# Key planes laid out for transfers and matmuls of 128 rows, and stores in groups of four tiles

## What was changed

Stores of key planes and values go out for four tiles at a time (`GT = 4`); context loads stay at two (`LG`). The planes are kept in two DRAM tensors: `kA_d` holds the first two planes with row (head dimension, plane), so that a pair's 64 dimensions make 128 rows; `kB_d` holds the third plane, range by range, so that each row's range can be read as two halves, again 128 rows. The score of a bank is now one matmul of 128 rows by 128 columns over `kA` and one or two over the halves in `kB`, with queries laid out to match (zeros where the other head or half is). The absolute value on ScalarE and the maximum on VectorE for each tile become one reduction over four tiles on VectorE. To make room, the scaled keys are made in place, the first remainder has one buffer, and some tiles of other stages move into a shared area. Not shown: those moves, and the semaphores and counts that follow.

```diff
-        self.kT3_d = nc.dram_tensor("kT3_d", [D, 3, KEYS], BF16, kind="Internal").ap()
+        self.kA_d = nc.dram_tensor("kA_d", [D, 2, KEYS], BF16, kind="Internal").ap()
+        self.kB_d = nc.dram_tensor("kB_d", [D * KEYS], BF16, kind="Internal").ap()
         self.v_d = nc.dram_tensor("v_d", [NP, P, KT, 2 * HD], F32, kind="Internal").ap()
...
+def plane_three(env, k):
+
+    k0 = k // KeyValueLoads.RANGE * KeyValueLoads.RANGE
+    w = min(KeyValueLoads.RANGE, KEYS - k0)
+    return env.kB_d[k0 * D:(k0 + w) * D].rearrange("(h k) -> h k", k=w), k - k0
...
-    GT = 2
+    LG, GT = 2, 4
     LAG, AHEAD = 2, 2
     FIRST = 3
     EVENTS = KT + LAG
     SPLITS, RAW = 3, 3
-    GROUPS = -(-KT // GT)
+    LOADS, GROUPS = -(-KT // LG), -(-KT // GT)
...
-        self.raw = [sb(f"ctxT{i}", [P, ND, GT * P]) for i in range(self.RAW)]
+        self.raw = [sb(f"ctxT{i}", [P, ND, LG * P]) for i in range(self.RAW)]
         self.c_hi, self.c_lo = ([sb(f"ctxT_{n}{i}", [P, ND, P], F32R) for i in range(self.SPLITS)] for n in ("hi", "lo"))
         self.w_hi, self.w_lo, self.bkv = sb("w_hi", [P, ND, 2 * D], F32R), sb("w_lo", [P, ND, 2 * D], F32R), sb("bias", [P, 2 * D])
         self.k3 = sb("k3", [P, 2, 3, ND, GT * P], BF16)
-        self.kn, self.kd = [sb(f"kn{i}", [P, D]) for i in range(2)], [sb(f"kd{i}", [P, D]) for i in range(2)]
+        self.kn = [sb(f"kn{i}", [P, D]) for i in range(3)]
         self.ks = [sb(f"ks{i}", [P, 2, H]) for i in range(2)]
-        self.r1 = [sb(f"r1{i}", [P, ND, P]) for i in range(2)]
+        self.r1 = sb("r1", [P, ND, P])
         self.vt = [sb(f"values{i}", [P, NP, GT, 2 * HD]) for i in range(2)]
-        self.vacc, self.vabs = env.vmax, [sb(f"vabs{i}", [P, D]) for i in range(2)]
+        self.vacc, self.vtop = env.vmax, sb("vtop", [P, D])
...
-        w, i, k0 = self.width(g), g % self.RAW, g * self.GT * P
+        w, i, k0 = sum(self.rows(t) for t in self.loaded_with(g)), g % self.RAW, g * self.LG * P
         if g >= self.RAW:
-            sp.wait_ge(self.lo_made, self.group(g - self.RAW)[-1] + 1)
+            sp.wait_ge(self.lo_made, self.loaded_with(g - self.RAW)[-1] + 1)
         sp.dma_start(self.raw[i][:, :, 0:w], self.env.ins["ctxT"].rearrange("(c p) k -> p c k", p=P)[:, :, k0:k0 + w]).then_inc(self.raw_loaded[i], 16)
...
+        if j % LG == 0 and j // LG + self.RAW < self.LOADS:
+            self.load(sp, j // LG + self.RAW)
         if j < KT and j == self.group(j // GT)[-1]:
             g = j // GT
...
             sp.wait_ge(self.lo_ready, t + 1)
+            k0, w = g * GT * P, self.width(g)
+            third, at = plane_three(self.env, k0)
             for a in range(3):
-                sp.dma_start(kT3_d[:, a, :].rearrange("(g p) k -> p g k", p=P)[:, :, g * GT * P:g * GT * P + self.width(g)],
-                             self.k3[:, g % 2, a, :, 0:self.width(g)]).then_inc(self.k_stored[g % 2], 16)
+                dst = self.env.kA_d[:, a, k0:k0 + w] if a < 2 else third[:, at:at + w]
+                sp.dma_start(dst.rearrange("(g p) k -> p g k", p=P), self.k3[:, g % 2, a, :, 0:w]).then_inc(self.k_stored[g % 2], 16)
...
-                last = nc.tensor.transpose(self.kTbank[:, g * P:g * P + n], self.kd[t % 2][0:n, g * P:(g + 1) * P], ident[0:n, 0:n])
+                last = nc.tensor.transpose(self.kTbank[:, g * P:g * P + n], self.kn[t % 3][0:n, g * P:(g + 1) * P], ident[0:n, 0:n])
...
-        t = j - 1
-        if 0 <= t < KT:
-            g, n = t // self.GT, self.rows(t)
-            act.wait_ge(self.v_ready, t + 1)
-            if t >= 2:
-                act.wait_ge(self.v_maxed, t)
-            nc.scalar.activation(self.vabs[t % 2][0:n, :].rearrange("p (a d) -> p a d", a=NP), self.vt[g % 2][0:n, :, t % self.GT, :], ACT.Abs
-                                 ).then_inc(self.vabs_ready, 1)
...
-            nc.scalar.copy(self.k3[:, g % 2, 1, :, self.in_group(t)], self.r1[t % 2][:, :, 0:n]).then_inc(self.mid_ready, 1)
+            nc.scalar.copy(self.k3[:, g % 2, 1, :, self.in_group(t)], self.r1[:, :, 0:n]).then_inc(self.mid_ready, 1)
...
+            heads = self.kn[j % 3][0:n, :].rearrange("p (h d) -> p h d", h=H)
             pool.wait_ge(self.kn_ready, j + 1)
-            if j >= 2:
-                pool.wait_ge(self.kT_full, j - 1)
-            nc.gpsimd.tensor_tensor(self.kd[j % 2][0:n, :].rearrange("p (h d) -> p h d", h=H), self.kn[j % 2][0:n, :].rearrange("p (h d) -> p h d", h=H),
-                                    repeat(self.ks[j % 2][0:n, 0, :].rearrange("p (h a) -> p h a", a=1), 2, HD), ALU.mult).then_inc(self.kd_ready, 1)
+            nc.gpsimd.tensor_tensor(heads, heads, repeat(self.ks[j % 2][0:n, 0, :].rearrange("p (h a) -> p h a", a=1), 2, HD), ALU.mult).then_inc(self.kd_ready, 1)
...
-        t = j - 2
-        if 0 <= t < KT:
-
-            n = self.rows(t)
-            dve.wait_ge(self.vabs_ready, t + 1)
-            dve.wait_ge(self.v_maxed, t + 1)
-            nc.vector.tensor_tensor(self.vacc[0:n, :], self.vacc[0:n, :], self.vabs[t % 2][0:n, :], ALU.max).then_inc(self.v_maxed, 1)
+        t = j - 1
+        if 0 <= t < KT and t == self.group(t // self.GT)[-1]:
+
+            g, n, k = t // self.GT, self.rows(t), len(self.group(t // self.GT))
+            dve.wait_ge(self.v_ready, t + 1)
+            dve.wait_ge(self.v_maxed, g + 1)
+            top, acc = self.vtop[0:n, :], self.vacc[0:n, :]
+            st(nc.vector.tensor_reduce(top.rearrange("p (a d) -> p a d", a=NP), self.vt[g % 2][0:n, :, 0:k, :].rearrange("p a t d -> p a d t"), X, ALU.max,
+                                       apply_absolute_value=True))
+            nc.vector.tensor_tensor(acc, acc, top, ALU.max).then_inc(self.v_maxed, 1)
         if j < KT:
-            n, kn = self.rows(j), self.kn[j % 2]
+            n, kn = self.rows(j), self.kn[j % 3]
             dve.wait_ge(self.k_full, j + 1)
             if j >= 2:
                 dve.wait_ge(self.kd_ready, j - 1)
+            if j >= 3:
+                dve.wait_ge(self.kT_full, j - 2)
             nc.vector.tensor_tensor(kn[0:n, :], self.kbank[j % 2][0:n, :], self.bkv[0:n, 0:D], ALU.add).then_inc(self.k_used, 1)
...
-            if t >= 2:
-                dve.wait_ge(self.lo_ready, t - 1)
+            if t >= 1:
+                dve.wait_ge(self.lo_ready, t)
             src = self.kTbank.rearrange("p (g k) -> p g k", g=ND)[:, :, 0:n]
-            nc.vector.tensor_tensor(self.r1[t % 2][:, :, 0:n], src, self.k3[:, (t // self.GT) % 2, 0, :, self.in_group(t)], ALU.subtract).then_inc(self.r1_ready, 1)
+            nc.vector.tensor_tensor(self.r1[:, :, 0:n], src, self.k3[:, (t // self.GT) % 2, 0, :, self.in_group(t)], ALU.subtract).then_inc(self.r1_ready, 1)
...
-                dve.wait_ge(self.vabs_ready, j - self.GT)
+                dve.wait_ge(self.v_maxed, g)
...
-        q3 = sb("q3", [C, H, P], BF16)
+        q3 = sb("q3", [P, 3, NP, P], BF16)
...
-                dst = qT_ps.bitcast(BF16)
-                for h in range(H):
-                    last = nc.tensor.transpose(dst[:, h * C:(h + 1) * C], q3[:, h], env.identb[0:C, 0:C])
-                last.then_inc(qT_full, 1)
+                for i in range(3):
+                    dst = env.bank[5 + i].bitcast(BF16)
+                    for p in range(NP):
+                        last = nc.tensor.transpose(dst[:, p * P:(p + 1) * P], q3[:, i, p], env.identb[:])
+                    last.then_inc(qT_full, 1)
...
-                for part in range(3):
-                    last = nc.vector.tensor_copy(q3[:, :, part:3 * HD:3], heads[0:C])
+                by_head = q[:].rearrange("p (a u d) -> p u a d", u=2, d=HD)
+                for u in range(2):
+                    lanes = slice(u * C, (u + 1) * C)
+                    for kind, side in ((0, 0), (0, 1), (1, 0), (2, 1)):
+                        last = nc.vector.tensor_copy(q3[lanes, kind, :, u * 2 * HD + side:(u + 1) * 2 * HD:2], by_head[lanes, u])
...
+    EARLY_RANGES = 3
+    STORED_EARLY = 5
...
-        self.ring_words = env.common[:, KEYS:KEYS + self.RING * self.RANGE]
-        self.kT = self.ring_words.bitcast(BF16).rearrange("p (i u k) -> p i u k", i=self.RING, u=2)
+        n = self.RING * self.RANGE
+        ring = env.common[:, KEYS:KEYS + n // 2 + n // 4].bitcast(BF16)
+        self.kA = ring[:, 0:n].rearrange("p (i k) -> p i k", i=self.RING)
+        self.kB = ring[:, n:].rearrange("p (i k) -> p i k", i=self.RING)
+        sides = env.common[:, KEYS + n // 2 + n // 4:KEYS + n // 2 + n // 4 + NP * P].bitcast(BF16)
+        self.q_sides = sides.rearrange("p (s a n) -> p s a n", s=2, a=NP)
...
     def load_keys(self, sp, n):
-        p, r = divmod(n, self.NR)
+        (p, r), i = divmod(n, self.NR), n % self.RING
         k0, k1 = self.RANGES[r]
-        src = self.env.kT3_d[p * 2 * HD:(p + 1) * 2 * HD].rearrange("(u d) a k -> (d a) u k", u=2)[:, :, k0:k1]
-        sp.dma_start(self.kT[0:3 * HD, n % self.RING, :, 0:k1 - k0], src).then_inc(self.k_loaded[n % self.RING], 16)
```

(72 more changed lines are left out.)

38 lines of the change are left out of this document (15 added, 23 removed).

## The computation

```python
kv = (cond @ Wkv + bkv).reshape(1, -1, 2, H, hd)      # H = 16 heads, hd = 32
k, v = (kv[:, :, 0], kv[:, :, 1])
...
q = _fq_sym(q, axis=-1)                                # max/127 scales, rounded
k = _fq_sym(k, axis=-1)
v = _fq_sym(v, axis=2)
attn = jnp.einsum('bhqd,bhkd->bhqk', q, k)
attn = jax.nn.softmax(attn.astype(jnp.float32), axis=-1)
attn = _fq_unsigned(attn, axis=-1)
out = jnp.einsum('bhqk,bhkd->bhqd', attn, v)
```

## The kernel as it stood

| what | value |
|---|---|
| median of 3 runs | 1543.14 us (1491.07 to 1546.09) |
| the profiled execution's own time | 1484.41 us |
| its span, slowest core | 1482.6 us |
| spans of the 8 cores | 1461.0 to 1482.6 us |
| mean granted TensorE clock | 0.904 to 0.914 |
| TensorE matmul busy | 1218.1 us (82%) |
| VectorE busy | 957.5 us (65%) |
| ScalarE busy | 521.3 us (35%) |
| GpSimd busy | 534.9 us (36%) |
| DMA | 286.56 MB, mean 193 GB/s, 262605 packets |

### Its profile

How to read it: one execution, slowest core, us unless ns; L and a number is a source line. 1 busy time by engine, 2 the same in 40 slices (tenths; PEclk the granted TensorE clock), 3 DMA queues, 4 the chain that set the end, 5 groups by cost and what they waited for, 6 DMA issues and landing times. The chain is left out here.

```text
span 1482.6 us, 19049 instructions; the slowest of 8 cores (1461.0 to 1482.6 us)
## 1 busy us (share of the span) xinstructions
PE 1218.1 (82%) x6707; PEld 792.8 (53%) x6707; DVE 957.5 (65%) x2001; ACT 521.3 (35%) x821; POOL 534.9 (36%) x457
## 2 busy tenths in 40 slices
PE   4899969989998979998699999456566676698857
PEld 3575655665765857565466667134344453255622
DVE  3687656675785886478565568568767773467842
ACT  2242322322422333232232234146665672451001
POOL 2354433433444544234344434155444431042100
PEclk9999989999999999998899999557877788898979
DMA  8899999999989568245999999989999977898000
GB/s 231 216 214 233 219 207 216 233 197 256 205 133 219 131 177 179 50 100 149 270 202 258 244 160 174 166 222 252 234 246 226 238 193 235 267 300 271 1 4 4
DMA packets 262605, 286.56 MB, mean 193 GB/s; under 512 B 32296, under 2 KB 196648, under 8 KB 262384
## 3 DMA queue, kind: packets, MB, share of 16 engines
q1 hardware_dynamic: 248832, 259.12, 77.9%
q10 hardware_dynamic: 13680, 26.23, 6.2%
HBM read 219.61 MB, written 65.71 MB: 192 GB/s over the span
## 5 line engine op out<-in xcount | busy, mean ns | idle before, releaser
L318 PE MATMUL banks<-kv_w_hi,kv_ctxT_hi 128*128 128x512 f32 x808 | 342.6, 424 | 26.1 <-POOL kv_ctxT_lo L392 17.4
L318 PE MATMUL banks<-kv_w_hi,kv_ctxT_lo 128*128 128x512 f32 x808 | 322.8, 400 | 0.0
L318 PE MATMUL banks<-kv_w_lo,kv_ctxT_hi 128*128 128x512 f32 x808 | 322.6, 399 | 0.0
L408 POOL TENSOR_TENSOR kv_kd<-kv_kn,kv_ks 128x512 f32<-128x512 f32 (+1 forms) x101 | 106.0, 1049 | 338.2 <-DVE kv_kn L453 338.2
L318 PEld LDWEIGHTS banks<-kv_w_hi,kv_ctxT_hi 128*128 128x128 f32 x808 | 156.4, 194 | 92.0 <-issue 63.8
L392 POOL TENSOR_TENSOR kv_ctxT_lo<-kv_ctxT,kv_ctxT_hi 128x512 fp32r<-128x512 f32 (+1 forms) x101 | 136.5, 1352 | 149.0 <-ACT kv_ctxT_hi L354 149.0
L318 PEld LDWEIGHTS banks<-kv_w_hi,kv_ctxT_lo 128*128 128x128 f32 x808 | 155.7, 193 | 36.5
L318 PEld LDWEIGHTS banks<-kv_w_lo,kv_ctxT_hi 128*128 128x128 f32 x808 | 156.7, 194 | 29.0 <-issue 1.0
L1650 POOL TENSOR_TENSOR ca_values<-ca_values,ca_v_scale_inv 128x1088 f32<-128x1088 f32 (+1 forms) x48 | 118.9, 2481 | 145.6 <-DMA ca_values<-v_d 134.3
L385 ACT CAST kv_k<-kv_r 128x512 bf16<-128x512 f32 (+1 forms) x101 | 62.1, 615 | 286.4 <-DVE kv_r L461 286.4
L1470 PE MATMUL banks<-common,qT 128*64 128x512 bf16 (+1 forms) x416 | 84.7, 499 | 94.3 <-DMA common<-kT_d 59.8
(11 more groups left out here) (398 smaller groups left out, 1906.8 us busy)
## 6 DMA issues: line engine op xcount, KB each, us to landing
kT_d<-kv_k SPq DMA_DIRECT2D x150, 256.0 KB, 11.3
common<-kT_d SPq DMA_DIRECT2D x48, 768.0 KB, 11.6
kv_ctxT<-ctxT SPq DMA_DIRECT2D x50, 512.0 KB, 10.8
v_d<-kv_values SPq DMA_DIRECT2D x50, 512.0 KB, 12.1
common<-ctxT SPq DMA_DIRECT2D x24, 1024.0 KB, 17.5
common<-ctx ACTq DMA_DIRECT2D x48, 512.0 KB
ca_values<-v_d SPq DMA_DIRECT2D x40, 544.0 KB, 8.4
common<-L_ffn_Wg SPq DMA_DIRECT2D x8, 1024.0 KB, 12.4
```

The costliest lines, as they stand in the source:

```text
L318: last = self.env.nc.tensor.matmul(bank, a[:, c, :], b[:, c, f], start=c == 0 and m == 0, stop=c == ND - 1 and m == 2)
L408: nc.gpsimd.tensor_tensor(self.kd[j % 2][0:n, :].rearrange("p (h d) -> p h d", h=H), self.kn[j % 2][0:n, :].rearrange("p (h d) -> p h d", ...
```

## A guess before measuring

The prediction took a loop of waits from key stores through ScalarE and VectorE to TensorE to bound the front, and full DMA engines the cross attention. 35 - 3 + 5, about 37 us off 1491, gave 1454 us, range 1418 to 1498.

## Timing with the edit

The edit saved 3.6% of the run time.

The changed kernel takes 1438.26 us, median of 4 runs (1430.31 to 1456.78), beside 1517.11 us for the kernel before in the same comparison. The ratio is 0.9642, 95% interval 0.956 to 0.9723: 3.6% faster. The two medians alone would say 5%; the ratio leaves out the slow runs, 1543.14 and 1546.09 us before and 1456.78 us after. The profiled execution took 1430.31 us.

What follows compares the result with a forecast made beforehand.

Steps and rivals of the forecast that it cites:

- The front: late key stores hold ScalarE, ScalarE holds VectorE, VectorE holds TensorE; groups of four end it, for about 35 us: Until about 950 us: ScalarE's 97.6 us store wait goes almost wholly; some 35 of TensorE's 41.8 us wait come off.
- Work taken off ScalarE and VectorE lies off the path; the reduction over four tiles gives most of it back: Front part: removing absolute values and three quarters of the 859 ns maxima gains nothing, since VectorE waits for TensorE there.
- A longer last store costs 3 us at the hand-over: Between front part and cross attention: the longer last store costs perhaps 3 us.
- the bytes stay the same, so a full DMA stays the bound: Cross attention, about 300 us: DMA at 0.95 stays the limit; transfers over 128 rows in place of 96 gain 5 us.
- The serial full-width matmuls add 25 us of TensorE time inside its waits: Cross attention scores: full-width matmuls one after the other add perhaps 25 us, mostly inside TensorE's 59.8 us wait for keys.
- The strongest way to the slower side, 1510 us,: Bursts of three 512 KB stores delay context loads, and matmuls add 25 us to cross attention: 1510 us; chance slower 0.06.

## Review

### Why the prediction was right in its direction and range, and where a step of it failed

The measured outcome is 3.6% faster (ratio 0.9642, interval 0.956 to 0.9723; 1438 us in the median). It has two causes of about the same size: the number of rows to which a key load goes (26.3 us of the cross attention), and key stores that land before their buffer is wanted (25.5 us of the front part). The key loads of the cross attention went to 96 rows and now go to 128; with loads to 96 rows and the old layout in DRAM put back, and all else of the change kept, the kernel took 0.9952 of the time before, and the cross attention 315 us in place of 279. With that same layout, but the loads spread over 128 rows, it was 0.9687 and 279 us. The front part, up to the last projection, gave the other half: 923.5 to 898.0 us.

- **The front: late key stores hold ScalarE, ScalarE holds VectorE, VectorE holds TensorE; groups of four end it, for about 35 us.** The mechanism held and the size was off. ScalarE's wait for key stores went from 84.5 us to nothing (medians of the cores), yet TensorE's wait for VectorE only from 40.5 to 21.9 us, and the part got 25.5 us shorter. The term was mis-sized: the forecast took nearly all of that wait for the stores' work, and half of it stays when no store is late, in 18 waits of at most 4.7 us on the slowest core, where one had lasted 12.8. TensorE's idle time in the part fell by 23 us (87.0 to 63.7), nearly the whole gain. The forecast also gave the gain to the grouping alone. Groups of four with the old layout do suffice (899.2 us); but groups of two with the new layout do as well (898.3 us), and only with both undone does the part return to 920.1. That the new layout does the same was seen by no step of the forecast: with it and groups of two, a value store behind key stores lands in 11.5 us in place of 17.9, and ScalarE waits 32.0 us for key stores in place of 80.8.
- **Work taken off ScalarE and VectorE lies off the path; the reduction over four tiles gives most of it back.** The first half held. Made alone in the kernel before (there over two tiles), it gave no gain: 1.0141 of the time (1.0062 to 1.022), with ScalarE's wait for stores at 75 us. The size was off: the reduction over four tiles takes 3734 ns, so 97.1 us in all, and with the 20.5 us of the maxima behind it VectorE has 31 us more to do than the 86.8 us of maxima before. ScalarE is rid of 63.6 us of absolute values. Neither is seen in the time.
- **A longer last store costs 3 us at the hand-over.** Neither shown nor refuted: the cross attention takes 278.8 us with groups of four and 277.1 with groups of two, while the cores of one kernel lie 13 us or more apart. With loads to 96 rows the groups of four took 9 us more.
- **Cross attention: "the bytes stay the same, so a full DMA stays the bound", 5 us gained.** This is the step that failed, by 21 us: the stretch went from 305.1 to 278.8 us. A full DMA is a number of packets times what each takes, and that was not fixed by the bytes. Packets of 4096 bytes took 268 ns in the mean into 96 rows and 183 ns into 128 (medians 272 and 159). Those of the value loads, unchanged, took 251 and 238 ns, so the gain is in the keys; behind shorter key loads the values landed in 5.5 us in place of 8.9. The rate rose from 240 to 273 GB/s while the busy share fell from 0.95 to 0.84. The landings of the kernel before hid the loss: 768 KB of keys landed in 11.6 us and 544 KB of values in 8.4 (medians of the whole run), the same rate per byte. But both were in one queue, and a landing held the wait for what lay ahead: of two value loads of 544 KB on the slowest core, the one issued at 1062.8 us, with the last load ahead of it landing 2.1 us later, landed after 5.6 us, and the one issued at 1040.4 us, with 11.7 us until that landing, after 14.0. That the rows of the transfer are what counts is shown by the experiments: the same 768 KB from the same DRAM layout landed in 7.3 us in place of 11.2 when they went to 128 rows (1.5 times). Why a packet to 96 rows takes longer, no run shows.
- **The serial full-width matmuls add 25 us of TensorE time inside its waits.** Held, near enough in size too. All score matmuls together keep TensorE busy for 116.5 us where the narrow ones took 84.7, so 32 us more. It cost nothing, though the waits that hold it are now mostly for VectorE (39.9 of 61.7 us) and no longer for keys: with narrow matmuls on transfers of 128 rows the cross attention took 277.2 us, the same within 2 us. The granted clock of that stretch is 0.90 with wide and 0.83 with narrow matmuls. That fits TensorE's whole busy time there, which is only 15 us longer with the wide ones (196.0 and 181.3 us), though their score matmuls take 36 us more (116.5 and 80.1): part of the added work is paid back by quicker matmuls elsewhere (the transposes of the attention weights took 230 ns in the mean beside 246, 970 to 1130 us on the slowest cores). No run sets the clock alone, so how much of it is the clock is not shown.
- **The strongest way to the slower side, 1510 us,** needed burst stores that delay the context loads, and wide matmuls that cost 25 us. TensorE waited 8.5 us for the transposed context on the slowest core before and 10.6 us after, and the matmuls cost nothing. Nor does its figure follow from its terms: 1491 and 25 us alone are 1516.

The forecast time of 1454 us was 16 us too long, inside its range. That it came so near is luck, since the two errors lay on opposite sides: 10 us too much from the front, and 24 us too little from the cross attention with its hand-over (2 us forecast, 26.3 measured).

### What to carry to other kernels

Where the DMA engines' busy share is near 1 (0.95 here), look at the time of one packet, not only at bytes: share x engines x time / packets. Landings in one queue hide which load is slow (here 768 KB to 96 rows landed in 11.6 us and 544 KB to 128 rows in 8.4, the same rate per byte, with packets of 272 and 233 ns in the median), so compare with a stretch that has only transfers to 128 rows before taking a rate for the limit. And a change of several parts can hold two sufficient causes: here, in the front part, undoing one alone shows nothing, and only undoing both names them. Last, the busy times of two groups of matmuls can overlap, and then their sum overstates the work (168 us by the sum, 116.5 us taken together).

### What the runs showed of the hardware that was not expected

- The layout in DRAM of what is stored matters beyond the size of its packets: with packets of 512 bytes in both, planes stored to the two new tensors (rows of a plane 2 x 25,616 bytes apart, or blocks of 4 KB rows) let the value store behind them land in 11.5 us, and planes stored to one tensor (rows of a plane 3 x 25,616 bytes apart) in 17.9 us, on the slowest cores. Why is not shown; the layouts of the two new tensors were not tried apart.
- More TensorE work at the same length of the stretch came with a higher granted clock: 119.7 of 160 us busy at 0.92, against 110.5 at 0.81, on the slowest cores.
- VectorE's quantising of the values (same instruction, same shape) took longer when the stretch got shorter: 56.3 us in all before and 70.1 after, in the medians of the cores. Lines of the slowest cores, of the kernel before, and then of the changed one (count: min/median/max ns, first to last start):

```profile
L1782 DVE TENSOR_SCALAR ca_vq<-ca_values x48: 648/722/3031, 972.1 to 1218.1; 128x1088 bf16<-128x1088 f32 x40, 128x960 bf16<-128x960 f32 x8
```

```profile
L1795 DVE TENSOR_SCALAR ca_vq<-ca_values x48: 648/1167/3007, 948.5 to 1167.0; 128x1088 bf16<-128x1088 f32 x40, 128x960 bf16<-128x960 f32 x8
```

  The minimum is the same and the median is 1167 ns in place of 722. Four cores of the changed kernel have a median of 1120 to 1447 ns and the other four one of about 727, so it is the slow instructions that became more, and not each that became slower. The long ones run beside GpSimd's scaling of the values: of the 320 of shape 128x1088 that the eight cores of each kernel have, the 161 before and 113 after that met no work of GpSimd took at most 728 and 729 ns, while the 100 and 149 that took over 1000 ns all had that scaling beside them for at least 0.42 of their time. It does not slow every one: 29 and 30 that had it beside them for over half of their time took at most 740 ns. Why is not shown. In 160 us in the middle of the cross attention, on the slowest cores, this quantising is most of what VectorE's busy time grew by: 28.6 us before and 53.2 after, of 116 and 144 in all.
